# Decoder layer: the mask of self-attention's second pass, as zeros set by GpSimd in the probabilities

## The edit

In the second pass the mask product is left out, and the score matmuls start their bank themselves. After the exponential, GpSimd sets the masked probabilities to zero in place, with two `affine_select` a unit: one for the queries after the window, one for those before it, neither touching the columns of the four global queries. In the first key tile only the 124 keys that are not global are selected. The product with V waits for `masked` in place of `probs_ready`. GpSimd's work is put into a plan, `SELF_POOL`. The key tiles of the second pass are now the tokens 132 to 259 (124 keys and the four global ones) and 4 to 131 of the extended row, and its query columns begin at token 0. So the result comes out in the tokens' own order: the residual is read from `x` itself, no longer from a rolled copy, and the result is stored by one DMA in place of three.

```diff
+SELF_POOL = """resid m m m p3q m m m p3k m m m m m m neg m m"""
+    key0 = (132, 4)
 # store
-                    sp.dma_start(x_out[o.n][4:P + 4], xo[o.slot][:, 0, :]).then_inc(x_stored[o.slot], 16)
-                    sp.dma_start(x_out[o.n][P + 4:sq], xo[o.slot][0:P - 4, 1, :]).then_inc(x_stored[o.slot], 16)
-                    sp.dma_start(x_out[o.n][0:4], xo[o.slot][P - 4:P, 1, :]).then_inc(x_stored[o.slot], 16)
+                    sp.dma_start(x_out[o.n].rearrange("(t p) e -> p t e", p=P), xo[o.slot][:]).then_inc(x_stored[o.slot], 16)
 # GpSimd
+                    elif kind == "m" and attend is not None:
+                        b, (t, h0, nh, cols) = attend, unit(E_ORDER[i])
+                        rows, token = ((P - 4, 132), (P, 4))[t]
+                        pr = probs[E_ORDER[i]][0:rows, :].rearrange("p (h c) -> p h c", c=cols)
+                        after, upto = token + HALF + 1, min(cols, token + rows - HALF - 1)
+                        lone_wait(pool, ready, n_const, (probs_ready, b.count(units, i + 1)))
+                        nc.gpsimd.affine_select(out=pr[:, :, after:cols], in_=pr[:, :, after:cols], compare_op=ALU.is_ge, fill=0.0,
+                                                base=token + HALF - after, pattern=[[0, nh], [-1, cols - after]],
+                                                channel_multiplier=1).then_inc(masked, 1)
+                        lone_wait(pool, ready, n_const, (masked, b.count(2 * units, 2 * i + 1)))
+                        nc.gpsimd.affine_select(out=pr[:, :, 4:upto], in_=pr[:, :, 4:upto], compare_op=ALU.is_ge, fill=0.0,
+                                                base=4 + HALF - token, pattern=[[0, nh], [1, upto - 4]],
+                                                channel_multiplier=-1).then_inc(masked, 1)
 # TensorE, second pass
-                scores(e_bank[e % 2], E_ORDER[e], False, srows + 3, kst[b.slot], qst[b.slot],
-                       lambda h: h % 8 * 2 + h // 8).then_inc(st_done, 1)
+                t, h0, nh, cols = unit(E_ORDER[e])
+                for i in range(nh):
+                    j = (h0 + i) % 8 * 2 + (h0 + i) // 8
+                    last = nc.tensor.matmul(e_bank[e % 2][:, i * cols:(i + 1) * cols], kst[b.slot][0:srows + 3, j, key0[t]:key0[t] + P],
+                                            qst[b.slot][0:srows + 3, j, 0:cols], start=True, stop=True)
+                last.then_inc(st_done, 1)
 # TensorE, product with V
-                pe.wait_ge(probs_ready, b.count(units, PV_AFTER[g]))
+                pe.wait_ge(masked, b.count(2 * units, 2 * PV_AFTER[g]))
```

More of the change, by code:

```diff
@@ L18 @@
 NSLOT = 6
+HALF = 32
 Q_PARTS = ((0, 1, 2), (3, 4), (5,))
@@ L117, in unit, with self_attention @@
     return 1, 3 * (u - 8), min(3, 16 - 3 * (u - 8)), 164
-def self_attention(nc, nb, d, heads, xT_in, xr_in, weights, x_out, ident_f, ident_b, mask0, mask1):
+def self_attention(nc, nb, d, heads, xT_in, x_in, weights, x_out, ident_f, ident_b, mask0, mask1):
     wqk, wv, wo, bqk, bv, bo = weights
@@ L195, in self_attention @@
         probs_ready = sem("probs_ready")
+        masked = sem("masked")
         turned = sem("turned")
@@ L236, in step @@
                     lone_wait(sp, ready, n_const, (y_ready, attend.count(1, -2)))
-                    sp.dma_start(xb[attend.slot][:], xr_in[attend.n].rearrange("(t p) e -> p t e", p=P)).then_inc(xb_loaded[attend.slot], 16)
+                    sp.dma_start(xb[attend.slot][:], x_in[attend.n].rearrange("(t p) e -> p t e", p=P)).then_inc(xb_loaded[attend.slot], 16)
                 if new is not None:
@@ L262, in _ @@
             for i in range(3):
-                sp.wait_ge(x_stored[i], 48 * ((nb - i + 2) // 3))
+                sp.wait_ge(x_stored[i], 16 * ((nb - i + 2) // 3))
         @block.gpsimd
@@ L273, in _ @@
             pool.wait_ge(ready, n_const)
-            def third(b, i):
-                pool.wait_ge(p2_ready, b.count(2, i + 1))
-                nc.gpsimd.tensor_tensor(part[i][2][:], rest[i][:], part[i][1][:], ALU.subtract).then_inc(p3_ready, 1)
             def step(ahead, new, front, attend, end):
[L280 to L298, removed]
@@ new lines, in step @@
+                for kind, i in numbered(SELF_POOL):
+                    if kind == "resid" and attend is not None:
+                        b = attend
+                        pool.wait_ge(xb_loaded[b.slot], (b.turn + 1) * 16)
+                        nc.gpsimd.tensor_tensor(xb[b.slot][:], xb[b.slot][:],
+                                                b_o[:].unsqueeze(1).broadcast_to([P, qt, d]), ALU.add).then_inc(resid_ready, 1)
+                    elif kind in ("p3q", "p3k") and new is not None:
+                        f = ("p3q", "p3k").index(kind)
+                        pool.wait_ge(p2_ready, new.count(2, f + 1))
+                        nc.gpsimd.tensor_tensor(part[f][2][:], rest[f][:], part[f][1][:], ALU.subtract).then_inc(p3_ready, 1)
+                    elif kind == "m" and attend is not None:
[11 more added lines that the diff above has]
+                                                channel_multiplier=-1).then_inc(masked, 1)
+                    elif kind == "neg" and front is not None:
+                        b = front
+                        pool.wait_ge(s_read, b.count(units, units))
+                        wait(pool, nm_done, b.count(1, 0))
+                        nc.gpsimd.tensor_tensor(nm_parts[:, :, 0, :], negmax[:], ones, ALU.mult).then_inc(nm_step, 1)
+                        pool.wait_ge(nm_step, b.count(4, 1))
+                        nc.gpsimd.tensor_tensor(nm_rest[:], negmax[:], nm_parts[:, :, 0, :], ALU.subtract).then_inc(nm_step, 1)
+                        pool.wait_ge(nm_step, b.count(4, 2))
+                        nc.gpsimd.tensor_tensor(nm_parts[:, :, 1, :], nm_rest[:], ones, ALU.mult).then_inc(nm_step, 1)
+                        pool.wait_ge(nm_step, b.count(4, 3))
+                        nc.gpsimd.tensor_tensor(nm_parts[:, :, 2, :], nm_rest[:], nm_parts[:, :, 1, :], ALU.subtract).then_inc(nm_step, 1)
@@ L325, in project_v, with scores @@
                     for k in range(dk):
-                        last = nc.tensor.matmul(f_bank[0][:, t * d:(t + 1) * d], xT[b.slot][:, k, t * P:(t + 1) * P],
+                        last = nc.tensor.matmul(f_bank[0][:, t * d:(t + 1) * d], xT[b.slot][:, k, key0[t]:key0[t] + P],
                                                 w_v[:, k, :], start=(k == 0), stop=(k == dk - 1))
                 last.then_inc(v_done, 1)
-            def scores(bank, u, first, rows, still, moving, order):
+            def scores(bank, u, still, moving):
                 t, h0, nh, cols = unit(u)
@@ L335, in scores @@
                 for i in range(nh):
-                    j = order(h0 + i)
-                    last = nc.tensor.matmul(bank[:, i * cols:(i + 1) * cols], still[0:rows, j, t * P:(t + 1) * P],
-                                            moving[0:rows, j, wide - cols:wide], start=False, stop=True, skip_group_check=True)
+                    j = h0 + i
+                    last = nc.tensor.matmul(bank[:, i * cols:(i + 1) * cols], still[0:srows, j, t * P:(t + 1) * P],
+                                            moving[0:srows, j, wide - cols:wide], start=False, stop=True, skip_group_check=True)
                 return last
@@ L345, in scores_max @@
                 wait(pe, s_read, b.count(units, u - 1))
-                scores(s_bank[u % 2], u, True, srows, qst[b.slot], kst[b.slot], lambda h: h).then_inc(s_done, 1)
+                scores(s_bank[u % 2], u, qst[b.slot], kst[b.slot]).then_inc(s_done, 1)
             def scores_exp(b, e):
@@ L366, in times_v @@
                         _, h0, _, cols = unit(u)
-                        last = nc.tensor.matmul(o_bank[g // 2][32 * i:32 * i + dh + 1, (g % 2 + 1) * sq - cols:(g % 2 + 1) * sq],
+                        last = nc.tensor.matmul(o_bank[g // 2][32 * i:32 * i + dh + 1, g % 2 * sq:g % 2 * sq + cols],
                                                 v[b.slot][:, t, h, :], probs[u][:, (h - h0) * cols:(h - h0 + 1) * cols],
@@ L503, in step @@
                         dve.wait_ge(resid_ready, o.count(1, 1))
-                        wait(dve, x_stored[o.slot], o.turn * 48)
+                        wait(dve, x_stored[o.slot], o.turn * 16)
                         y = xo[o.slot]
@@ L1019, in _, with decoder_layer @@
             run_stages(dve, nb, step)
-def decoder_layer(nc, x, xT, xr, ctx_in, attn, xattn, w_inT, b_in, w_out, b_out, out, x1, x2, x2T, hs):
-    nb, s, d = x.shape
+def decoder_layer(nc, like, xT, x, ctx_in, attn, xattn, w_inT, b_in, w_out, b_out, out, x1, x2, x2T, hs):
+    nb, s, d = like.shape
     heads = 16
@@ L1062, in _ @@
                     then(nc.gpsimd.memset(mask0[0:n_global, :, :], 0.0))
-            self_attention(nc, nb, d, heads, xT, xr, attn, x1, ident_f, ident_b, mask0, mask1)
+            self_attention(nc, nb, d, heads, xT, x, attn, x1, ident_f, ident_b, mask0, mask1)
```

(5 more changed lines are left out.)

## The program it belongs to

```python
# x: (64, 256, 256) f32, ctx: (64, 120, 256) f32; 16 heads of 16
def _block_mask(seq_len):                       # NUM_GLOBAL = 4, BLOCK_SIZE = 64
    window = jnp.abs(i - j) <= 32
    glob = (i < 4) | (j < 4)
    return window | glob
def _L0_attn_ref(x, ...):
    q, k, v = proj(Wq, bq), proj(Wk, bk), proj(Wv, bv)
    scores = jnp.einsum('bhsd,bhtd->bhst', q, k) * 16 ** -0.5
    scores = jnp.where(_block_mask(S), scores, -jnp.inf)
    attn = jax.nn.softmax(scores, axis=-1)
    out = jnp.einsum('bhst,bhtd->bhsd', attn, v)
    return out.reshape(B, S, 256) @ Wo.T + bo
x = _layernorm(x + _L0_attn_ref(x, ...))
x = _layernorm(x + _L0_xattn_ref(x, ctx, ...))  # cross-attention, not changed
x = _layernorm(x + _L0_ffn_ref(x, ...))         # quantized feed-forward, not changed
```

## The kernel as it stood

| what | value |
|---|---|
| time, median of 3 runs | 3484.59 us (3483.15 to 3486.28) |
| time of the profiled execution | 3486.84 us |
| span in the profile | 3485.0 us |
| busy over the span: TensorE, VectorE, ScalarE, GpSimd | 3040.7, 2375.9, 1759.3, 757.0 us |
| TensorE's granted clock, mean of the span | 0.932 of full speed |
| batch entries in the stretch 430 to 870 us | 18 (144 matmuls of V's projection, 8 each), 24.4 us each |

### Its profile

The page is one execution under the profiler, slowest core; times in us unless marked ns, Lnnn a source line. Parts: engine busy times, 40 slices in busy tenths (PEclk is TensorE's granted clock), DMA queues, the critical chain, the costliest instruction groups (busy, mean ns, idle before and its releaser), DMA issues. The chain is left out here.

```text
span 3485.0 us, 75455 instructions
## 1 busy us (share of the span) xinstructions
PE 3040.7 (87%) x22162; PEld 2089.0 (60%) x22354; DVE 2375.9 (68%) x5422; ACT 1759.3 (50%) x3331; POOL 757.0 (22%) x1022
## 2 busy tenths in 40 slices
PE   5999999999999999994887777887777399899998
PEld 3666666666666666663555555555555244488887
DVE  3666666666666666663667777777777588677776
ACT  2444444444444444442555555555555278644444
POOL 3111112111111111111222222222222044311111
PEclk9999999999999999996888888888888699999999
DMA  6767667677677676654767777777776277655554
GB/s 86 105 99 104 100 100 103 99 101 102 99 100 103 98 104 100 100 81 79 131 134 137 137 137 140 141 136 139 137 138 133 66 272 303 257 181 185 195 191 145
DMA packets 392912, 461.33 MB, mean 132 GB/s; under 512 B 94736, under 2 KB 310928, under 8 KB 392848
## 3 DMA queue, kind: packets, MB, share of 16 engines
q1 hardware_dynamic: 392848, 460.53, 67.0%
HBM read 163.59 MB, written 117.44 MB: 81 GB/s over the span
## 5 line engine op out<-in xcount | busy, mean ns | idle before, releaser
L430 ACT ACTIVATE probs<-bank 128x512 f32<-128x512 f32 (+2 forms) x896 | 509.3, 570 | 321.9 <-PE bank L337 315.4
L333 PE MATMUL bank<-mask,ident_b 128*128 128x512 bf16 (+2 forms) x1600 | 583.4, 368 | 66.9 <-DVE negmax L475 40.7
L475 DVE TENSOR_REDUCE negmax<-bank 128x2 f32<-128x512 f32 (+2 forms) x896 | 556.9, 644 | 59.5 <-PE bank L337 59.0
L957 DVE TENSOR_REDUCE negmax<-bank 128x4 f32<-128x480 f32 x512 | 320.2, 647 | 203.2 <-PE bank L775 203.0
L1398 PE MATMUL bank_f<-w2q,hq 128*128 128x256 f32 x2048 | 445.1, 381 | 7.2 <-ACT hq L1413 7.2
L1398 PEld LDWEIGHTS bank_f<-w2q,hq 128*128 128x128 f32 x2048 | 391.1, 191 | 61.2 <-ACT hq L1413 7.5
L903 ACT ACTIVATE probs<-bank 120x512 f32<-120x512 f32 x512 | 303.6, 596 | 223.6 <-PE bank L786 223.0
L337 PE MATMUL bank<-kst,qst 96*128 96x256 bf16 (+1 forms) x2048 | 333.1, 253 | 13.3 <-issue 9.9
L337 PE MATMUL bank<-qst,kst 99*128 99x256 bf16 (+1 forms) x2048 | 331.9, 253 | 3.9 <-issue 0.2
L775 PE MATMUL bank<-kst,qst 96*128 96x120 bf16 x2048 | 213.9, 251 | 114.8 <-DMA kst<-part2k 66.5
L318 PE MATMUL bank<-xT,w_qk 128*128 128x260 f32 x1024 | 272.1, 389 | 20.9 <-DVE bank L451 20.7
(11 more groups left out here) (166 smaller groups left out, 4938.0 us busy)
## 6 DMA issues: line engine op xcount, KB each, us to landing
hidden_scratch<-hid SPq DMA_DIRECT2D x96, 512.0 KB, 2.6
back<-hidden_scratch SPq DMA_DIRECT2D x96, 512.0 KB, 5.2
qst<-part0q SPq DMA_DIRECT2D x192, 130.0 KB, 3.8
kst<-part0k SPq DMA_DIRECT2D x192, 130.0 KB, 4.5
qst<-part0q SPq DMA_DIRECT2D x192, 128.0 KB, 3.8
xT<-in_xT SPq DMA_DIRECT2D x64, 260.0 KB, 2.8
qst<-part1q SPq DMA_DIRECT2D x128, 130.0 KB, 5.0
kst<-part1k SPq DMA_DIRECT2D x128, 130.0 KB, 5.7
```

The lines of the kernel that those rows point to most:

```text
L333: nc.tensor.matmul(bank[:, 0:nh * cols], ident_b[:], (mask0, mask1)[t][:, 0:nh, :], start=True, stop=False, skip_group_check=True)
L430: nc.scalar.activation(probs[u][:], e_bank[i % 2][:, 0:nh * cols], ACT.Exp, scale=float(dh) ** -0.5).then_inc(probs_ready, 1)
L475: nc.vector.tensor_reduce(negmax[:, t, h0:h0 + nh], s_bank[i % 2][:, 0:nh * cols].rearrange("p (h k) -> p h k", k=cols), AX.X, ALU.max, ne ...
L957: nc.vector.tensor_reduce(negmax[:, 2 * i:2 * i + 2, :].rearrange("p h t -> p (h t)"), s_bank[i % 2][:, 0:4 * skv].rearrange("p (a k) -> p ...
```

## Forecast, written ahead of the run

TensorE was taken as the bound before, at 24.4 us a batch; after, GpSimd's 19.3 us, a late unit's wait and the last V product close a 23.4 us step, gaining 64 us: 3420 us, range 3340 to 3530.

## Timing with the edit

Change in run time: +5.5%.

| kernel | time, us | against before |
|---|---|---|
| before | 3485.44 (3483.15 to 3487.28) | |
| after | 3676.64 (3669.95 to 3682.04) | 1.0548 of before, 95% interval 1.0531 to 1.0565 |

A forecast was written before the change was run, and what follows sets the result against it.

The forecast's parts named there:

- What the selects cost on GpSimd: Second pass, GpSimd: 28 selects a batch, 0.89 or 0.93 us a full unit, about 12.4 us for all 14 units.
- handoffs: GpSimd, second pass: each select needs a handoff of 0.08 us, 2.2 us more a batch.
- The gain on TensorE: Second pass: mask products removed at 0.22 us each, about 2.9 us a batch, 187 us if TensorE stayed the only bound.
- how a step closes: End of a self-attention step: GpSimd's work, a late unit's wait and the last V product close it at about 23.4 us.
- GpSimd's 19.3 us: GpSimd's whole work a batch: selects 12.4, handoffs 2.2 and existing work 4.7 us, nearly as much as TensorE's remaining 21.5.
- a wait for a late unit: GpSimd, in order, waits for a unit's late probabilities; part of the 23.4 us step, given no size of its own.
- GpSimd's 4.7 us a batch: Work GpSimd already does in self-attention before the change, from 83.80/18, counted into its 19.3 us.
- The way to slower: Selects half again as long beside VectorE: 12.4 grows to 18.6 us, step about 27, near 3650 us; slower had chance 0.32.
- A lower clock from idle gaps: TensorE: idle gaps could lower its clock, as in cross-attention, and eat the gain; no size given.

## Looking back

### Why the prediction was wrong

The prediction was 3420 us and faster; measured were 3676.64 us, 191 us slower.

**The main cause.** A step of self-attention is a ring of waits. VectorE ends its work of a step with the last row maximum; GpSimd splits the maxima into three bf16 parts; TensorE turns the split and multiplies V; VectorE takes V over and begins again. Before, the ring took 23.96 us. The change puts 28 selects a batch into GpSimd's queue, 24 of them ahead of that split. In the changed kernel the maxima wait 1.66 us for their split, TensorE stands still for 2.0 us, and V behind this pause takes 3.17 us on the mean in place of 1.99, at a granted clock of 0.59 in the window read: the ring takes 27.29 us. With the selects alone left out the kernel took 3407.2 us and the ring 22.75 us, so the selects cost 269 us. A single idle operation of 1.60 us a batch put before the split, with no selects, took 3608.4 us: 201 us of it.

**Where the time of a step went.** Of the 4.54 us between 27.29 and 22.75, 1.58 are the later start of the split, 1.17 the slower V and 1.77 a longer run of VectorE. Of these 1.77, 0.92 are normalizations that fell on GpSimd's addition to the residual, and 0.37 the wait for the product that follows the late V. Only 0.46 are small operations that ran beside selects. In the run with the idle operation, VectorE's run was 20.23 us behind a slow V and 18.97 us, as without it, behind a V at full clock: most of what VectorE loses follows from the late V.

**What the selects cost on GpSimd: right.** They were put at 0.89 and 0.93 us a unit from two selects at the kernel's start. Measured were 0.94 and 0.98 us (372 + 566 and 528 + 448 ns), and GpSimd was busy 277.37 us in 16 batches, 17.3 us each, where 17.1 were expected without handoffs.

**The gain on TensorE: mis-sized.** It was put at 2.9 us a batch, 187 us if TensorE stayed the only bound. With the selects left out it was 76 us. TensorE's 96% busy time hid that the step was a ring with VectorE's run of 19.89 us in it; leaving the selects and the mask products out shortened the step by 1.21 us, 0.95 of them in that run, as VectorE works through the run's second half without a pause.

**The step that failed: how a step closes.** The prediction let GpSimd's 19.3 us, a wait for a late unit and the last product with V close a step of about 23.4 us. In the changed kernel that product does not wait: in the traced step it began right behind V, 2.2 us after the last select, and the earlier ones waited 0.2 us a step (3.3 us in 16 steps). With the selects moved to spare tiles and no product waiting for them the kernel took 3665.1 us, much the same. GpSimd's total is not the bound either, as it is idle for 37% of the 440 us read. Its order counts: what stands behind the selects, not the selects' sum. The prediction counted the split among GpSimd's 4.7 us a batch, and left its wait, and all that waits for it, at nothing. With V's product put ahead of the turn of the split, so that it fills the pause, the kernel took 3556.77 us, 120 us less than changed.

**The way to slower: the time was near, the reason not.** The prediction gave 3650 us for selects half again as long beside VectorE. That 3650 lies near the time is luck: the selects were 5% longer than estimated, not half again. It was VectorE's operations that were longer: the normalization 879 ns against 422, while its reductions out of PSUM stayed at 676 against 678 ns. A lower clock from idle gaps was named, with no size and no gap; V's matmuls went from 392 to 554 ns.

The Trainium skill, page "SBUF — State Buffer", section "Who interferes with whom", says that a VectorE instruction with two SBUF inputs contends with a GpSimd instruction that reads SBUF. The trace agrees: the normalization reads two SBUF tiles, and the 14 of 32 that took over 0.6 us all ran beside the addition to the residual; the reductions read PSUM and did not change.

**The largest idle row was not the cause.** GpSimd waited 5.4 us a step for the residual's load (85.8 us in 16 steps). With that addition put last, the same idle time ended with the first probabilities instead (111.2 us in the same stretch). The kernel took 3589.81 us, 87 us less, with the normalizations no longer beside the addition and back at 422 ns, and V at full clock in 30 of 63 steps instead of 3.

**Left open.** The new token order and the single store were not tried alone; they are part of the 76 us of the run without selects. Why V keeps the full clock behind a pause in some steps and not in others is not shown. Nor was the cure tried that the ring suggests: the split ahead of the last selects in GpSimd's plan. In the traced step four selects ran between 651.02 and 653.07, while the maxima were ready at 651.38.

### What to carry to other kernels

Before work is given to an engine that looks free, list what stands behind it in that engine's queue and who waits for it; follow one step as a ring, from an instruction to its next turn, in the trace. An engine busy for 96% need not be the bound alone: if another engine's run spans the whole ring, work taken from the first is worth only what shortens that run. A short pause on TensorE may cost about its own length once more, through the clock of what follows and through what a late result then runs beside: 1.60 us put before the split cost 3.14 us a step.

### What the runs showed of the hardware

The clock could fall after a pause of only 2.0 to 2.2 us: behind 1.99 us without a matmul, V ran at a granted clock of 0.59, and behind 2.15 us, in the run with an idle operation put before the split, at 0.50, which is the lower of the two levels, 1.2 GHz of 2.4. It did not fall each time. V ran at full clock behind such a pause in 3 of 63 steps of the changed kernel, in 24 of 63 with the idle operation before the split, and in 30 of 63 with the residual's addition put last. A pause of 0.41 us at the same place, in the run without selects, left it at 1.00.

A small VectorE operation can lose much beside GpSimd: the one on 128x2 elements with two SBUF inputs, `newton<-newton`, took 406 ns on the mean in the changed kernel, where it always ran beside a select, and 161 ns before. It goes the other way too: 12 of 130 selects of 124x182 elements took 0.48 to 0.6 us, where most took 0.35; each of the 12 ran beside a normalization.
